# Two adaLN blocks on eight cores: the first attention's half-0 scores through a ring of six PSUM banks, and a reordered rotation

## The chip, the cores and the metric

The kernel runs on all eight cores of one Trainium2 chip. Each core handles one of the eight samples on its own, so there is no communication between cores. The metric is the device time in microseconds of the slowest core. Engines are named as in the profile: PE (TensorE), PEld (its weight load), DVE (VectorE), ACT (ScalarE), POOL (GpSimd), SP (SyncE, which only issues DMAs here).

## The reference, cut to what matters

Each sample is 256 tokens of width 128. Two layers follow one another, each a modulated layer norm, an attention, a second modulated norm and a mixture of experts. Only the first attention is touched. It treats the 256 tokens as one sequence split in two halves of 128 (half 0 and half 1 in the kernel), with 16 heads of width 64:

```python
q = _apply_rope(q, cos, sin); k = _apply_rope(k, cos, sin)      # rotation of queries and keys
scores = einsum('bhid,bhjd->bhij', q, k) / sqrt(D)
kerple = -softplus(log_p) * log1p(softplus(log_a) * |i - j|)    # a table per head and distance
combined = concat([scores, kerple], heads)                      # 32 channels per (i, j)
refined = gelu(combined @ w1 + b1) @ w2 + b2                    # an MLP over the heads
scores = scores + kerple + refined, causal mask, softmax over j, @ v, @ w_o
```

## The kernel before, in words

Every engine has its own instruction list, written out by hand in one order; engines meet only through semaphores. The lists are in the functions under `build` (POOL from line 1533, ACT from 1582, DVE from 1654, PE from 1878, SP from 1499). What the change touches lies in the first attention, class `Attention0`, and in the stretch from about 9 to 31 us.

Heads are handled in four quads (g = 0 to 3) for each half h. For a quad the work runs through four engines:

- **P(h,g)**, `pe_project`, L454: four 128x128 matmuls on PE (eight passes in the trace) put the queries and keys of the quad into one of two PSUM banks (0 and 1, by g % 2). It may start when the product of two quads earlier has been read (`rope_parts`).
- **The rotation product**, `dve_rope`, L467: one DVE instruction of 128x1024 multiplies the bank with the cosine and sine tables into one of two buffers `parts`. It waits for P(h,g), and for the rotation sums of two quads earlier (`rope_done`).
- **The rotation sums**, `pool_rope`, L475 and L476: two POOL instructions of 128x256, a subtraction and an addition of parts, write the rotated `qk`.
- **S(h,g)**, `pe_score`, L499: the score matmuls on PE, sixteen passes for half 0. For half 0 all four quads write the same four banks 4 to 7 (`quad_ps[1]`), one bank per head, so S(0,g) waits until ACT has copied the quad before (`s_act`).
- **The score copy**, `act_scores`, L517: for half 0 one ACT instruction of 128x512 scales and copies the four banks into `scores`.

PE issues these in the order P(0,0), P(0,1), P(0,2), S(0,0), P(0,3), S(0,1), P(1,0), S(0,2), P(1,1), S(0,3). Then come five matmuls on zeros that keep PE busy (`keep_warm`, L138, ten passes), and then the steps of the MLP over the heads. There are six low steps n = 0 to 5 for half 0: T(n) transposes score blocks on PE (L564); ACT (`act_ta`, L574) and DVE (`dve_tb`, L579) each copy one half of the result to SBUF; H(n) is the hidden layer on PE (L592), ACT applies gelu (L600), L(n) is the output layer on PE (`pe_logits`, L608), and DVE (`dve_logits`, L621 and L622) adds the table `add_tab` and takes row maxima. The PSUM banks of T are a ring of three, so T(3) waits for the DVE logits of step 0. P(1,2) and P(1,3) with their rotations, and two parts of the modulation matmuls (L1426), lie between these steps.

Two tables are finished on DVE. `dve_mix_table` (L406) scales the mix table, and when it is done SP issues six DMAs (`sp_windows`, L430) that lay windows of it into the operands of H. In the DVE list it stands between the products of (0,0) and (0,1). `dve_add_table` (L409, then L412) scales the add table and adds bias and mask; it stands after the products of (1,0) and (1,1), ahead of the copy for T(0). Its end (`tabs` at 2), with the last modulation matmul, also releases SP to load the expert weights.

The tight waits of PE in this stretch are these:

```python
pe.wait_ge(self.rope_done, QUADS * h + g + 1)   # pe_score
if h == 0:
    since(pe, self.s_act, g)
```

Of the kernel before, what the change touches and what calls it, by code (L numbers as in the profile page):

```python
# [298 lines left out]
class Attention0:  # L299
# [3 lines left out]
    def __init__(self, k, norms):  # L303
# [43 lines left out]
        (self.proj_done, self.rope_parts, self.rope_done, self.s_done, self.s_act, self.s_dve, self.v_done,  # L347
         self.v_out) = (sem(f"a0_{n}") for n in ("proj", "rope_parts", "rope", "s", "s_act", "s_dve", "v", "v_out"))
# [109 lines left out]
    def dve_rope(self, dve, h, g):  # L458

        at = QUADS * h + g  # L460
        if g == 0:
            dve.wait_ge((self.rope_loaded0, self.rope_loaded1)[h], 16)
        dve.wait_ge(self.proj_done, at + 1)
        since(dve, self.rope_done, at - 1)
        tables = self.rope[:, h].unsqueeze(2).broadcast_to([P, 2, 4, P])
        places = self.proj_ps[g % 2].rearrange("p (n t) -> p n t", n=4).unsqueeze(1).broadcast_to([P, 2, 4, P])
        dve.tensor_tensor(self.parts[:, g % 2], places, tables, ALU.mult).then_inc(self.rope_parts, 1)  # L467

    def pool_rope(self, pool, h, g):

        pool.wait_ge(self.rope_parts, QUADS * h + g + 1)
# [3 lines left out]
        pool.tensor_tensor(turned[:, low], by_cos[:, low], by_sin[:, high], ALU.subtract)  # L475
        pool.tensor_tensor(turned[:, high], by_cos[:, high], by_sin[:, low], ALU.add).then_inc(self.rope_done, 1)  # L476

    def score_banks(self, h, g):

        return self.quad_ps[1 if h == 0 else g % 2]  # L480

    def pe_score(self, pe, h, g):

        pe.wait_ge(self.rope_done, QUADS * h + g + 1)
        if h == 0:
            since(pe, self.s_act, g)
        elif g == 0:
            pe.wait_ge(self.logit_out, sum(len(s) for s in STEPS[:STEPS_LOW - 2]))
            pe.wait_ge(self.rope_parts, HALVES * QUADS)
        elif g == 1:  # L490
            pe.wait_ge(self.logit_out, UPB)
        else:
            pe.wait_ge(self.s_act, QUADS + g - 1)
            pe.wait_ge(self.s_dve, g - 1)
        for kb in range(h + 1):
            for half in range(2):
                for hh in range(4):
                    r = slice(32 * hh, 32 * hh + 32)
                    mm = pe.matmul(self.score_banks(h, g)[:, hh, P * kb:P * kb + P], self.qk[r, 4 * g + 2 + half, tokens(kb)],  # L499
                                   self.qk[r, 4 * g + half, tokens(h)], start=(half == 0), stop=(half == 1),  # L500
                                   skip_group_check=True)
        mm.then_inc(self.s_done, 1)
# [3 lines left out]
    def score_parts(self, h, g, first, count):  # L506

        runs = slice(P * h // RUN, (P * h + P * (h + 1)) // RUN)
        dst = self.scores[:, runs, 4 * g + first:4 * g + first + count, :].rearrange("p g h i -> p h g i")
        src = self.score_banks(h, g)[:, first:first + count, 0:P * (h + 1)].rearrange("p h (g i) -> p h g i", i=RUN)  # L510
        return dst, src

    def act_scores(self, act, h, g):

        act.wait_ge(self.s_done, QUADS * h + g + 1)
        dst, src = self.score_parts(h, g, 0, 4 - 2 * h)
        act.activation(dst, src, ACT.Copy, scale=D0 ** -0.5).then_inc(self.s_act, 1)  # L517

    def dve_scores(self, dve, g):

# [4 lines left out]
    def pe_values(self, pe, n):  # L525
        if n == 0:
            pe.wait_ge(self.v_loaded, 16)
            pe.wait_ge(self.s_act, 2 * QUADS - 1)
# [26 lines left out]

    def pe_transpose(self, pe, n):
        if n == 0:
            pe.wait_ge(self.s_act, QUADS)
        if n == STEPS_LOW:
            pe.wait_ge(self.s_act, 2 * QUADS)  # L560
# [51 lines left out]
    def dve_logits(self, dve, n):  # L612

        if n == 0:
            dve.wait_ge(self.zeroed, self.ZEROED)
        keys = unit_keys(STEPS[n][0])
        dve.wait_ge(self.logit_done, n + 1)
        for i, u in enumerate(STEPS[n]):
            off, _ = unit_columns(u)
            c0 = L - IG - IG * u  # L620
            dve.memset(self.wait_cell[:, u:u + 1], 0.0)  # L621
            dve.tensor_tensor_reduce(self.probs[:, off:off + keys], self.step_ps(n)[:, i * keys:i * keys + keys],  # L622
                                     self.add_tab[:, c0:c0 + keys], 1.0, 3.0 * NEG, ALU.add, ALU.max,
                                     self.top[:, spot(u)]).then_inc(self.logit_out, 1)
# [833 lines left out]
def build(nc, k):  # L1458
# [75 lines left out]
    def _(pool):  # L1534
# [8 lines left out]
        a0.pool_future(pool)  # L1543
        for h in range(HALVES):
            for g in range(QUADS):
                a0.pool_rope(pool, h, g)
        for g in range(GROUPS // 2):
            a0.pool_shift(pool, g)
        for g in range(GROUPS // 2 + 1):
# [105 lines left out]
    def _(dve):  # L1655
# [17 lines left out]
        a0.dve_softplus(dve)  # L1673
        norms[1].dve_scale(dve, AT_A0, hx(1))
        norms[1].dve_modulate(dve, AT_A0, hx(1), 0, 0)
        a0.dve_rope(dve, 0, 0)
        a0.dve_mix_table(dve)
        for g in range(1, QUADS):
            a0.dve_rope(dve, 0, g)
        a0.dve_rope(dve, 1, 0)  # L1680
        a0.dve_rope(dve, 1, 1)
        a0.dve_add_table(dve)

        a0.dve_tb(dve, 0)
        for n in range(STEPS_LOW):
            if n + 1 < STEPS_LOW:
                a0.dve_tb(dve, n + 1)
            if n < 2:
                a0.dve_rope(dve, 1, n + 2)
            if n >= 1:  # L1690
                a0.dve_logits(dve, n - 1)
            if n == 2:
# [186 lines left out]
    def _(pe):  # L1879
# [15 lines left out]
        for g in range(QUADS):  # L1895
# [293 lines left out]
```

## Time and profile before

| | |
|---|---|
| median of 3 runs | 238.08 us (237.58 to 238.31) |
| the profiled execution's own time | 240.51 us |
| its span, on the slowest core (core 4) | 238.7 us |
| spans of the eight cores | 234.3 to 238.7 us |
| mean granted PE clock of the cores | 0.991 to 1.000 |
| PE busy | 219.5 us, 92% of the span |
| PEld busy | 192.2 us, 81% |
| DVE busy | 158.0 us, 66% |
| ACT busy | 110.6 us, 46% |
| POOL busy | 67.1 us, 28% |

The busy shares are averages over stages that have different limits. The profile is of one execution on its slowest core; a timeline row gives the start, the length, the engine, the source line, the operation with what it writes and reads, and how many instructions were merged, and in square brackets how long the engine had stood idle before it and what ended that. Matmuls overlap, so two PE rows in sequence may overlap by some 0.1 us although PE is simply busy. "issue" means that the engine waited for nothing that the profile shows.

### The profile page before, as it was taken

The page shows a single profiled execution, that of the slowest core. Times are in us where ns is not written, and L with a number is a line of the kernel's source. Part 1 is how long each engine was busy: PE and PEld are TensorE (multiplying, and loading weights), DVE is VectorE, ACT ScalarE, POOL GpSimd, SP SyncE. Part 2 cuts the span into 40 slices and gives each one's busy share as a digit, 9 for nine tenths or more (in the row PEclk, how much of TensorE's full clock was granted, in tenths as well). Part 3 has the DMA queues.
Part 4 walks back from the last instruction along what each step waited for, and adds up shares of the span by engine and source line. Part 5 has one row for each costly group of instructions (what it writes and reads, how often), then busy time and mean ns, then how long its engine had stood idle before and what let it go on. Part 6 is the DMA issues. An engine that isn't in the chain of part 4 may idle for free.

```text
span 238.7 us, 5289 instructions; the slowest of 8 cores (234.3 to 238.7 us)
## 1 busy us (share of the span) xinstructions
PE 219.5 (92%) x1887; PEld 192.2 (81%) x1887; DVE 158.0 (66%) x619; ACT 110.6 (46%) x289; POOL 67.1 (28%) x109
## 2 busy tenths in 40 slices
PE   8998988699898987899999989999969999999994
PEld 7987945464686666899999978888768999999994
DVE  2387576367846689647787754573657687777874
ACT  6522233248622492202125554576451566655662
POOL 4578333001520622203010000021314154523540
PEclk9999999999999999999999999999997999999999
DMA  6869999400600069996000013000000000000000
GB/s 178 181 155 203 203 310 340 149 0 4 246 0 1 3 217 296 318 321 258 0 4 0 3 33 143 4 1 0 3 0 0 3 1 3 1 3 1 3 11 11
DMA packets 8361, 21.56 MB, mean 90 GB/s; under 512 B 1712, under 2 KB 6064, under 8 KB 7696
## 3 DMA queue, kind: packets, MB, share of 16 engines
q1 hardware_dynamic: 7616, 20.31, 28.7%
q10 hardware_dynamic: 720, 0.92, 1.6%
q8 instruction: 15, 0.25, 0.4%
q14 instruction: 10, 0.08, 0.1%
HBM read 18.21 MB, written 0.13 MB: 77 GB/s over the span
## 4 chain that ended last, share of the span: by engine, by line
PE 80%; DVE 11%; ACT 3%; issue 3%; POOL 1%; DVEq 0%
PE bank L1314 12%; PE bank L1340 12%; PE bank L821 8%; PE bank L592 7%; PE bank L138 6%; PE bank L608 4%; PE bank L853 4%; PE bank L454 3%; PE bank L499 3%; PE bank L1077 3%; PE bank L1005 2%; PE bank L727 2%; PE bank L564 2%; PE bank L1044 2%; PE bank L741 2%
## 5 line engine op out<-in xcount | busy, mean ns | idle before, releaser
L1324 ACT ACTIVATE scores<-bank,pars 128x128 f32<-128x128 f32 x128 | 36.4, 370 | 27.5 <-PE bank L1314 27.5
L1340 PE MATMUL bank<-e_w,scores 128*128 128x128 f32 x256 | 34.4, 279 | 2.5 <-DVE scores L1368 2.2
L1314 PE MATMUL bank<-scores,e_w 128*128 128x128 f32 x256 | 35.3, 283 | 0.0
L1340 PEld LDWEIGHTS bank<-e_w,scores 128*128 128x128 f32 x256 | 31.5, 194 | 3.1 <-issue 2.6
L1314 PEld LDWEIGHTS bank<-scores,e_w 128*128 128x128 f32 x256 | 32.1, 197 | 0.2 <-issue 0.2
L821 PE MATMUL bank<-qk,e_w 128*128 128x128 f32 (+1 forms) x192 | 26.0, 278 | 0.0
L821 PEld LDWEIGHTS bank<-qk,e_w 128*128 128x128 f32 (+1 forms) x192 | 22.9, 182 | 0.7 <-issue 0.3
L592 PE MATMUL bank<-e_w,mlp_w 128*128 128x256 f32 (+4 forms) x88 | 20.7, 357 | 3.0 <-DVE e_w L579 1.6
L830 ACT ACTIVATE rope_parts<-bank 128x256 f32<-128x256 f32 (+1 forms) x24 | 9.1, 381 | 28.9 <-PE bank L821 24.1
L592 PEld LDWEIGHTS bank<-e_w,mlp_w 128*128 128x128 f32 x88 | 14.1, 189 | 8.1 <-ACT e_w L574 5.4
L574 ACT ACTIVATE e_w<-bank 64x256 f32<-64x256 f32 (+4 forms) x22 | 7.4, 338 | 28.2 <-PE bank L564 28.2
L138 PE MATMUL bank<-spare 128*128 128x128 f32 x96 | 17.1, 322 | 1.0 <-DVE spare L1656 1.0
L186 POOL TENSOR_TENSOR rstd<-var_plus_eps,neg_half 128x1 f32<-128x1 f32 x6 | 3.3, 551 | 47.8 <-DVE var_plus_eps L182 47.8
L1268 POOL TENSOR_SCALAR scores<-scores,pars 128x128 f32<-128x128 f32 x24 | 10.8, 456 | 21.0 <-DVE scores L1275 21.0
L138 PEld LDWEIGHTS bank<-spare 128*128 128x128 f32 x96 | 14.3, 223 | 2.5 <-DVE spare L1656 1.0
L662 POOL TENSOR_TENSOR logits_probs<-logits_probs,inv_row_sum 128x256 f32<-128x256 f32 (+5 forms) x8 | 7.9, 994 | 28.3 <-DVE inv_row_sum L669 28.3
L579 DVE COPY e_w<-bank 64x256 f32<-64x256 f32 (+4 forms) x22 | 8.3, 379 | 10.1 <-PE bank L564 9.7
L1368 DVE SCALAR_TENSOR_TENSOR scores<-bank,r_comb,scores 128x128 f32<-128x128 f32 x30 | 10.5, 349 | 6.3 <-PE bank L1340 5.9
L1029 ACT ACTIVATE logits_probs<-logits_probs 128x128 f32<-128x128 f32 (+1 forms) x32 | 12.3, 445 | 4.5 <-DVE logits_probs L1019 4.4
L600 ACT ACTIVATE hidden<-bank,cols 128x512 f32<-128x512 f32 (+4 forms) x22 | 13.1, 595 | 1.4 <-PE bank L592 1.4
L608 PE MATMUL bank<-hidden,mlp_w 128*64 128x256 f32 (+4 forms) x88 | 12.6, 366 | 0.8 <-ACT hidden L600 0.8
L838 DVE SCALAR_TENSOR_TENSOR rope_parts<-rope_parts,bank 128x256 f32<-128x256 f32 (+1 forms) x24 | 9.9, 414 | 4.9 <-ACT rope_parts L830 4.9
(183 smaller groups left out, 429.4 us busy)
## 6 DMA issues: line engine op xcount, KB each, us to landing
e_w<-in_e_w SPq DMA_DIRECT2D x4, 2048.0 KB, 19.7
e_w<-in_e_w SPq DMA_DIRECT2D x4, 960.0 KB, 11.7
e_w<-kerple_shifted SPq DMA_DIRECT2D x2, 1024.0 KB, 11.7
e_w<-in_w_qk SPq DMA_DIRECT2D x4, 256.0 KB, 6.0
e_w<-in_b_rows SPq DMA_DIRECT2D x1, 1024.0 KB, 5.0
a_w<-in_a_w SPq DMA_DIRECT2D x1, 849.0 KB, 6.5
e_w<-kerple_shifted SPq DMA_DIRECT2D x2, 256.0 KB, 3.8
w_v_o<-in_w_v SPq DMA_DIRECT2D x1, 512.0 KB, 14.8
```

The lines of the kernel that those rows point to most:

```text
L138: pe.matmul((k.spare_ps if bank is None else bank)[:, 0:P], k.spare, k.spare, start=True, stop=True)
L592: mm = pe.matmul(side_by_side(self.hid_ps[n % 2][:, a * w:a * w + w], STEPS[n]), weights, step_columns(values, STEPS[n]), start=True, stop ...
L600: act.activation(self.hid[:, n % 2, 0:2 * w], self.hid_ps[n % 2][:, 0:2 * w], ACT.Gelu, bias=self.cols[:, 3:4])\
L608: mm = pe.matmul(self.step_ps(n)[64 * half:64 * half + 64, 0:w], self.w2, self.hid[:, n % 2, half * w:half * w + w], start=False, stop=Tru ...
L821: mm = pe.matmul(self.up_place(h, u)[:, j, a, :], self.w[:, e, c0:c0 + n], self.xe[:, e, :], start=True, stop=True)
L838: dve.scalar_tensor_tensor(self.linear[0:n, at % 2], self.tanh[0:n, at % 2], 1.0, a[:, :, 0, :], ALU.add, ALU.mult)\
L1029: op = act.activation(self.probs[:, at % self.SLOTS, cols], self.masked[:, at % self.MASKED, cols], ACT.Exp, scale=-1.0, bias=self.low[:, ...
L1268: return eng.tensor_scalar(self.xe[:, g % self.XS, :], src, self.par(l, e), self.par(l, E1 + e), ALU.mult, ALU.add)
L1314: mm = pe.matmul(self.h_ps[g % self.UPS][:, P * fc:P * fc + P], self.w[:, i // HALVES, e, P * fc:P * fc + P], self.xe[:, g % self.XS, :], ...
L1324: op = act.activation(self.hid[:, g % self.HS, fc, :], self.h_ps[g % self.UPS][:, P * fc:P * fc + P], ACT.Gelu, bias=self.par(i // HALVES, ...
L1340: mm = pe.matmul(self.y_ps[g % 2][:, 0:P], self.hid[:, g % self.HS, fc, :], self.w[:, i // HALVES, e, F1 + P * fc:F1 + P * fc + P], start= ...
L1368: dve.scalar_tensor_tensor(dst, y, comb, self.acc, ALU.mult, ALU.add).then_inc(self.tw_done, 1)
```

## The change

Scores of half 0 no longer share four banks. They go through six banks (2 to 7) taken two at a time: pair `(2 * g + pair) % 3` of (4,5), (6,7), (2,3). ACT copies a quad with two instructions of 128x256, one per pair, instead of one of 128x512. S(0,g) waits for the copy of pair 2g - 1 rather than for the whole quad before.

The sums of quad (0,3) move from POOL to DVE, right after the product of (0,3). The mix table is scaled ahead of the product of (0,0) rather than behind it. On DVE the copy for T(0) now stands ahead of the product of (1,1), and the add table goes behind the product of (1,2), ahead of the copy for T(2). On PE P(1,1) moves behind S(0,3), and the `keep_warm` matmuls wait until six pairs are copied, because they write bank 3.

```diff
-        since(dve, self.rope_done, at - 1)
+        since(dve, self.rope_done, self.by_pool(at - 1))
+        if at == self.ROPE_DVE + 2:
+            dve.wait_ge(self.rope_done_dve, 1)
...
+    ROPE_DVE = QUADS - 1
+    def by_pool(self, quads):
+        return quads - (quads > self.ROPE_DVE)
...
+    def dve_rope_sum(self, dve):
+        self.rope_sum(dve, 0, self.ROPE_DVE).then_inc(self.rope_done_dve, 1)
+
+    def pair_banks(self, g, pair):
+        first = (4, 6, 2)[(2 * g + pair) % 3]
+        return self.k.banks[:, BANK * first:BANK * (first + 2)].rearrange("p (n s) -> p n s", n=2)
...
-        pe.wait_ge(self.rope_done, QUADS * h + g + 1)
+        pe.wait_ge(self.rope_done, self.by_pool(QUADS * h + g + 1))
+        if h == 0 and g == self.ROPE_DVE:
+            pe.wait_ge(self.rope_done_dve, 1)
         if h == 0:
-            since(pe, self.s_act, g)
+            since(pe, self.s_act, 2 * g - 1)
...
-        dst, src = self.score_parts(h, g, 0, 4 - 2 * h)
-        act.activation(dst, src, ACT.Copy, scale=D0 ** -0.5).then_inc(self.s_act, 1)
+        for pair in range(2 - h):
+            dst, src = self.score_parts(h, g, 2 * pair, 2)
+            act.activation(dst, src, ACT.Copy, scale=D0 ** -0.5).then_inc(self.s_act, 1)
...
         if n == 0:
-            pe.wait_ge(self.s_act, QUADS)
+            pe.wait_ge(self.s_act, 2 * QUADS)
...
         if n == 0:
             dve.wait_ge(self.zeroed, self.ZEROED)
+            dve.wait_ge(self.tabs, 2)
...
-                a0.pool_rope(pool, h, g)
+                if h > 0 or g != a0.ROPE_DVE:
+                    a0.pool_rope(pool, h, g)
...
-        a0.dve_rope(dve, 0, 0)
         a0.dve_mix_table(dve)
-        for g in range(1, QUADS):
+        for g in range(QUADS):
             a0.dve_rope(dve, 0, g)
+        a0.dve_rope_sum(dve)
         a0.dve_rope(dve, 1, 0)
+        a0.dve_tb(dve, 0)
         a0.dve_rope(dve, 1, 1)
-        a0.dve_add_table(dve)
-
-        a0.dve_tb(dve, 0)
         for n in range(STEPS_LOW):
             if n + 1 < STEPS_LOW:
                 a0.dve_tb(dve, n + 1)
             if n < 2:
                 a0.dve_rope(dve, 1, n + 2)
+            if n == 0:
+                a0.dve_add_table(dve)
...
-        for g in range(2):
-            a0.pe_project(pe, 1, g)
-            a0.pe_score(pe, 0, QUADS - 2 + g)
+        a0.pe_project(pe, 1, 0)
+        a0.pe_score(pe, 0, QUADS - 2)
+        a0.pe_score(pe, 0, QUADS - 1)
+        a0.pe_project(pe, 1, 1)
+        pe.wait_ge(a0.s_act, 2 * QUADS - 2)
         keep_warm(pe, k, 5, b[3])
         a0.pe_transpose(pe, 0)
```

The later counts of `s_act` (for half 1, for the values and for T(6)) are raised by the four extra copies; nothing else in them changes.

## Rows read from the trace of the kernel before

**Rows 1.** Spans and granted clock of single cores.

```profile
core 4: 238.7 us, clock 0.992
core 6: 236.0 us, clock 0.999
```

**Rows 2.** Timeline of PE on core 4, where it stalls in the half-1 scores.

```profile
43.01 1.72 PE L499 MATMUL bank<-qk 32*128 32x128 f32 x50 [1.44 <-issue]
```

**Rows 3.** Chain of work that ended last: start, length, engine, tile, line.

```profile
21.72 1.09 DVE kerple_bias_mask L412
```

**Rows 4.** Timeline of PE, 14 to 31 us.

```profile
14.73 0.73 PE L499 MATMUL bank<-qk 32*128 32x128 f32 x16 [0.43 <-POOL qk L476]
15.39 1.16 PE L454 MATMUL bank<-h,e_w 128*128 128x128 f32 x8
...
18.22 0.73 PE L499 MATMUL bank<-qk 32*128 32x128 f32 x16
18.88 1.16 PE L454 MATMUL bank<-h,e_w 128*128 128x128 f32 x8
19.96 0.73 PE L499 MATMUL bank<-qk 32*128 32x128 f32 x16
20.62 1.38 PE L138 MATMUL bank<-spare 128*128 128x128 f32 x10
21.93 0.43 PE L564 MATMUL bank<-cols,scores 32*128 32x32 f32 x4
23.28 0.68 PE L592 MATMUL bank<-e_w,mlp_w 128*128 128x128 f32 x4 [0.92 <-DVE e_w L579]
...
29.23 0.44 PE L608 MATMUL bank<-hidden,mlp_w 128*64 128x128 f32 x4
...
30.60 0.38 PE L564 MATMUL bank<-cols,scores 96*128 96x96 f32 x2
```

**Rows 5.** Timeline of DVE, 11 to 30 us.

```profile
11.70 1.23 DVE L467 TENSOR_TENSOR e_w<-bank,rope 128x1024 f32<-128x1024 f32 x1 [1.74 <-PE bank L454]
12.84 0.47 DVE L406 TENSOR_SCALAR kerple_shifted<-kerple_shifted,softplus 128x504 f32<-128x504 f32 x1
...
16.58 1.23 DVE L467 TENSOR_TENSOR e_w<-bank,rope 128x1024 f32<-128x1024 f32 x1 [0.67 <-PE bank L454]
...
21.21 0.47 DVE L409 TENSOR_SCALAR kerple_bias_mask<-kerple_bias_mask,softplus 128x504 f32<-128x504 f32 x1
...
22.84 0.29 DVE L579 COPY e_w<-bank 64x128 f32<-64x128 f32 x1
...
25.48 1.23 DVE L467 TENSOR_TENSOR e_w<-bank,rope 128x1024 f32<-128x1024 f32 x1 [0.66 <-PE bank L454]
27.18 0.36 DVE L579 COPY e_w<-bank 64x192 f32<-64x192 f32 x1 [0.48 <-PE bank L564]
28.10 1.23 DVE L467 TENSOR_TENSOR e_w<-bank,rope 128x1024 f32<-128x1024 f32 x1 [0.56 <-PE bank L454]
29.82 0.06 DVE L621 MEMSET wait_cell<- 128x1 f32 x1 [0.49 <-PE bank L608]
```

**Rows 6.** Timeline of POOL, the rotation sums.

```profile
13.01 0.89 POOL L475 TENSOR_TENSOR qk<-e_w 128x256 f32<-128x256 f32 x1 [3.31 <-DVE e_w L467]
...
16.69 0.74 POOL L476 TENSOR_TENSOR qk<-e_w 128x256 f32<-128x256 f32 x1
...
22.23 1.16 POOL L476 TENSOR_TENSOR qk<-e_w 128x256 f32<-128x256 f32 x1
```

**Rows 7.** Timeline of ACT, the mix table and the third score copy.

```profile
10.03 0.70 ACT L366 ACTIVATE kerple_shifted<-e_w,softplus 128x504 f32<-128x504 f32 x1
...
19.01 0.60 ACT L517 ACTIVATE scores<-bank 128x512 f32<-128x512 f32 x1 [1.15 <-PE bank L499]
```

**Rows 8.** Groups by line and shape: busy us, mean ns of one.

```profile
L830 ACT ACTIVATE rope_parts<-bank 128x256 f32<-128x256 f32 x16 | 6.1, 381 | 17.1 <-PE bank L821 17.1
...
L662 DVE TENSOR_TENSOR logits_probs<-logits_probs,inv_row_sum 128x384 f32<-128x384 f32 x1 | 0.6, 559 | 0.0
```

**Rows 9.** Timeline of SP: the mix windows' issue.

```profile
13.34 5.15 SPq L430 DMA_DIRECT2D e_w<-kerple_shifted  x6
```

More of the change, by code:

```diff
@@ L346, in __init__ @@
         self.mix_laid = [sem(f"a0_mix_laid{i}") for i in range(len(self.WINDOWS))]
-        (self.proj_done, self.rope_parts, self.rope_done, self.s_done, self.s_act, self.s_dve, self.v_done,
-         self.v_out) = (sem(f"a0_{n}") for n in ("proj", "rope_parts", "rope", "s", "s_act", "s_dve", "v", "v_out"))
+        (self.proj_done, self.rope_parts, self.rope_done, self.rope_done_dve, self.s_done, self.s_act, self.s_dve, self.v_done,
+         self.v_out) = (sem(f"a0_{n}") for n in ("proj", "rope_parts", "rope", "rope_dve", "s", "s_act", "s_dve", "v", "v_out"))
         (self.t_done, self.ta_out, self.tb_out, self.hid_done, self.gelu_done, self.logit_done, self.logit_out,
@@ L467, in dve_rope, with rope_sum @@
         dve.tensor_tensor(self.parts[:, g % 2], places, tables, ALU.mult).then_inc(self.rope_parts, 1)
-    def pool_rope(self, pool, h, g):
-        pool.wait_ge(self.rope_parts, QUADS * h + g + 1)
+    ROPE_DVE = QUADS - 1
+    def by_pool(self, quads):
+        return quads - (quads > self.ROPE_DVE)
+    def rope_sum(self, eng, h, g):
+        eng.wait_ge(self.rope_parts, QUADS * h + g + 1)
         low, high = slice(0, 4, 2), slice(1, 4, 2)
@@ L474, in pool_rope, with score_place @@
         turned = self.qk[:, 4 * g:4 * g + 4, tokens(h)]
[L475 to L480, printed above, removed]
+        eng.tensor_tensor(turned[:, low], by_cos[:, low], by_sin[:, high], ALU.subtract)
+        return eng.tensor_tensor(turned[:, high], by_cos[:, high], by_sin[:, low], ALU.add)
+    def pool_rope(self, pool, h, g):
+        self.rope_sum(pool, h, g).then_inc(self.rope_done, 1)
+    def dve_rope_sum(self, dve):
[3 more added lines that the diff above has]
+        return self.k.banks[:, BANK * first:BANK * (first + 2)].rearrange("p (n s) -> p n s", n=2)
+    def score_place(self, h, g, hh, kb):
+        cols = slice(P * kb, P * kb + P)
+        return self.pair_banks(g, hh // 2)[:, hh % 2, cols] if h == 0 else self.quad_ps[g % 2][:, hh, cols]
     def pe_score(self, pe, h, g):
-        pe.wait_ge(self.rope_done, QUADS * h + g + 1)
+        pe.wait_ge(self.rope_done, self.by_pool(QUADS * h + g + 1))
+        if h == 0 and g == self.ROPE_DVE:
+            pe.wait_ge(self.rope_done_dve, 1)
         if h == 0:
-            since(pe, self.s_act, g)
+            since(pe, self.s_act, 2 * g - 1)
         elif g == 0:
@@ L492, in pe_score @@
         else:
-            pe.wait_ge(self.s_act, QUADS + g - 1)
+            pe.wait_ge(self.s_act, 2 * QUADS + g - 1)
             pe.wait_ge(self.s_dve, g - 1)
@@ L498, in pe_score @@
                     r = slice(32 * hh, 32 * hh + 32)
-                    mm = pe.matmul(self.score_banks(h, g)[:, hh, P * kb:P * kb + P], self.qk[r, 4 * g + 2 + half, tokens(kb)],
+                    mm = pe.matmul(self.score_place(h, g, hh, kb), self.qk[r, 4 * g + 2 + half, tokens(kb)],
                                    self.qk[r, 4 * g + half, tokens(h)], start=(half == 0), stop=(half == 1),
@@ L509, in score_parts @@
         dst = self.scores[:, runs, 4 * g + first:4 * g + first + count, :].rearrange("p g h i -> p h g i")
-        src = self.score_banks(h, g)[:, first:first + count, 0:P * (h + 1)].rearrange("p h (g i) -> p h g i", i=RUN)
-        return dst, src
+        banks = self.pair_banks(g, first // 2) if h == 0 else self.quad_ps[g % 2][:, first:first + count]
+        return dst, banks[:, :, 0:P * (h + 1)].rearrange("p h (g i) -> p h g i", i=RUN)
     def act_scores(self, act, h, g):
         act.wait_ge(self.s_done, QUADS * h + g + 1)
-        dst, src = self.score_parts(h, g, 0, 4 - 2 * h)
-        act.activation(dst, src, ACT.Copy, scale=D0 ** -0.5).then_inc(self.s_act, 1)
+        for pair in range(2 - h):
+            dst, src = self.score_parts(h, g, 2 * pair, 2)
+            act.activation(dst, src, ACT.Copy, scale=D0 ** -0.5).then_inc(self.s_act, 1)
     def dve_scores(self, dve, g):
@@ L527, in pe_values @@
             pe.wait_ge(self.v_loaded, 16)
-            pe.wait_ge(self.s_act, 2 * QUADS - 1)
+            pe.wait_ge(self.s_act, 3 * QUADS - 1)
             pe.wait_ge(self.s_dve, QUADS - 1)
@@ L557, in pe_transpose @@
         if n == 0:
-            pe.wait_ge(self.s_act, QUADS)
+            pe.wait_ge(self.s_act, 2 * QUADS)
         if n == STEPS_LOW:
-            pe.wait_ge(self.s_act, 2 * QUADS)
+            pe.wait_ge(self.s_act, 3 * QUADS)
             pe.wait_ge(self.s_dve, QUADS)
```

## The prediction

> **What bounds the kernel now.** I began with the spans of the cores, because the metric is the slowest of eight. The profiled core 4 has 238.7 us, the next slowest 236.0 [rows 1]. The timeline of PE shows why: core 4 alone stalls 1.44 us for "issue" in the half-1 scores [rows 2]. The profiled execution took 240.51 us, 1.81 us more than its span; with 1.81 us around it, the 236.0 us of core 6 would give 237.8 us, close to the median of 238.08. So I take the stall as an event of this execution and not of the median. I make the sum on core 4's times, all of which lie before the stall, and set the difference on the median.
>
> Then I read the chain of waits, which in this stretch is mostly PE; the piece that is not, and that the change touches, is the last step of the add table on DVE [rows 3]. The timelines by engine show the stage. From 14.73 us to T(0) PE works without a gap: scores, projections, then ten warming passes [rows 4]. So scores do not wait for their banks today: what S(0,g) waits for is hidden under a projection. The idle time of PE lies ahead of S(0,0) (0.43 us, ended by POOL) and ahead of H(0) (0.92 us, ended by the DVE copy) [rows 4]. DVE has small idle stretches between 25 and 30 us, of 0.48, 0.56 and 0.49 us [rows 5].
>
> **The change part by part.**
>
> *Mix table first.* ACT writes the table by 10.73 [rows 7], and DVE stood idle for 1.74 us up to 11.70 [rows 5]. The scaling takes 0.47 us, so it ends at about 11.3 and costs nothing, with 0.4 us of cover; without cover, up to 0.47 us ahead of everything. What goes is its overlap with the first POOL sum: that took 0.89 us beside it, against 0.74 us for a sum that ran by itself [rows 5, 6]. S(0,0) waited for POOL, so I take -0.16 us, with 0 and -0.30 us as ends (0.30 is how long the scaling lasted after the sum had begun). P(0,2) ends at about 14.3 (14.73 less the idle 0.43) [rows 4], so it allows this. SP issues the mix windows some 2 us before 13.34 [rows 9]; H(0) waited for the DVE copy last and not for a DMA, so that gains nothing.
>
> The Trainium skill (SBUF — State Buffer, Who interferes with whom) says that a VectorE tensor_scalar in a two-port mode and a GpSimd instruction exclude each other for the whole length of the first to start. By this the sum lost the full 0.30 us, and the total below would be 0.14 us lower; the rows show 0.15 to 0.16.
>
> *The ring, the pair copies and S(0,3) moved ahead of P(1,1).* S(0,1) needs one pair: S(0,0) ends at 15.30, ACT takes it 0.06 us later (18.95 to 19.01 [rows 4, 7]), a copy of 128x256 from a bank takes 0.38 us by the nearest row [rows 8], and a handover to PE 0.15 us (23.13 to 23.28 [rows 4, 5]): 15.89. PE comes to it at 16.31, after P(0,3) (1.08 us from start to start, as from 18.88 to 19.96). S(0,2) has the same margin. So up to S(0,2) at 18.06 nothing changes but the -0.16.
>
> S(0,3) now follows S(0,2) at once and needs the first pair of S(0,2), since the ring is full. S(0,2) ends at 18.79, the copy runs from 18.85 to 19.23, and S(0,3) starts at 19.38, where PE would be free at 18.72 (0.66 us after S(0,2), as from 19.96 to 20.62). This is a new PE wait of 0.66 us, with P(1,1), the warming and T(0) behind it. Ends for the copy: 0.30 us (half the old copy) and 0.60 us (the old one whole); I take 0.38, the same shape from the same memory. S(0,3) is 0.58 us earlier than before, but P(1,1), which used to lie ahead of it, now lies behind: S(0,3) 0.66, P(1,1) 1.08, warming 1.31 (20.62 to 21.93). T(0) starts at 22.43, which is 0.50 us later than 21.93.
>
> T(0) also needs all eight copies: 20.11 + 0.06 + 2 x 0.38 + 0.15 = 21.08, covered by P(1,1) and the warming. The warming needs six, at 19.76, and is reached at 21.12.
>
> *Sums of (0,3) on DVE.* The product ends at 16.42 + 1.23 = 17.65 [rows 5]. A DVE instruction with two SBUF operands took 0.56 us for 384 columns [rows 8]; two of these end at 18.77, two at POOL's 0.74 us at 19.13; with the handover 18.92 to 19.28. Both are before 19.38, so the copy decides. The product (1,0) behind them on DVE ends by 20.4, long before T(0)'s copy.
>
> *DVE's copy for T(0) ahead of product (1,1) and add table.* T(0) ends at 22.43 + 0.43 = 22.86. The old copy started at 22.84, 0.48 us after T(0)'s end at 22.36, because the add table stood before it. The new one starts 0.06 us after the end: 22.92 + 0.29 + 0.15 = 23.36 for H(0), against 23.28. So most of the 0.50 us is given back: **+0.08 us**.
>
> The product (1,1) now runs behind this copy, to about 24.4; the copy for T(1), under 0.5 us, is done by 24.9, and DVE waited for P(1,2) until 25.48 anyway [rows 5]. H(1) stands behind P(1,2) on PE, so 0.6 us of cover remain.
>
> *Add table behind product (1,2).* Its two steps take 1.63 us from the first's start to the next instruction (21.21 to 22.84 [rows 5]), less the 0.09 us by which a scaling starts before a product ends (12.84 against 12.93): 1.54 us. The three idle stretches that it now fills before the logits of step 0 sum to 1.53 us. **+0.01 us** at T(3), the first PE instruction that waits for those logits (30.60 [rows 4]). The price assumes the same meeting with POOL as before, where the second step took 1.09 us and POOL's sum beside it 1.16 instead of 0.74 [rows 3, 6]: a DVE product still ends just before, and POOL's sums of it run beside the table. Without that meeting the step would be shorter, but PE's L(0) at 29.23 comes no earlier, so nothing is gained. The table ends at about 28.3; L(0) stands behind the modulation matmuls on PE, so these still release SP's expert loads last.
>
> *Sum.* +0.08 + 0.01 = +0.09 us, in which the first stage's -0.16 is contained. On the profiled execution 240.51 would become 240.6; on the median 238.08 becomes **238.2 us**. With the ends (copy -0.08 to +0.22, POOL -0.14 to +0.16) the difference lies between -0.13 and +0.47 us; with the runs shown at -0.5 to +0.23 around their median, the likeliest case reaches from 237.5 to 238.8.
>
> **The rivals.**
>
> 1. *The ring does let PE run through.* If the first pair of S(0,2) were free by 18.72, T(0) would start at 21.77, its copy end at 22.55 and H(0) start at 22.70: -0.58 us, 237.5 us. For it: S(0,3)'s other input, the DVE sums, can be ready by about then. Against it: ACT took up each score quad only 0.06 us after its last matmul [rows 4, 7], and a copy of 128x256 took 0.38 us [rows 8]; with these the ring has no free pair at 18.72.
>
> 2. *The stall of core 4 is in the usual runs and goes.* SP issues about 2 us earlier, so the DMA queue is ahead by as much at 41 us. If the stall is instructions coming late behind that queue, it can vanish: 238.17 - 1.44 = 236.7 us. Against it: 236.0 + 1.81 explains the median to 0.3 us without it [rows 1, 2].
>
> 3. *The add table loses its meeting with POOL.* DVE has no idle time left between product (1,2) and the logits of step 0. If POOL's second sum of (1,2) goes ahead of the table's last step, that step starts one sum of 0.74 us later [rows 6], and 1.54 + 0.74 - 1.53 = +0.75 us arrive at T(3) and all that follows: with +0.08, 238.9 us. It decides as soon as the table takes more than 1.53 us. For it: the step took 1.09 us for 504 columns, when the 0.56 us for 384 suggest some 0.7, so it has waited there already [rows 3, 8]. Against it: the order in which the two engines come is the one of before.
>
>    The Trainium skill (SBUF — State Buffer, Who interferes with whom) states that a VectorE instruction with two SBUF inputs and a GpSimd one that reads SBUF block each other entirely, whoever starts first holding out. The lengths in rows 3 and 6 agree with such a block, and the rule thus speaks against placing this step beside POOL's sums.
>
> **How the numbers follow.** The forecast gets 0.62, rival 1 0.13, rival 2 0.09, rival 3 0.16. About 0.3% (0.7 us) is what a measurement of this kernel can tell from no change, so "faster" is below 237.4 and "slower" above 238.8. Faster: all of rival 2 (0.09), nearly half of rival 1, which lies just inside the line (0.06), and the low end of the forecast (0.05): 0.20. Slower: rival 3's greater part (0.11) and the high end of the forecast (0.05): 0.16. The rest, 0.64, is no difference. The range reaches over rival 1 and rival 3 and leaves out rival 2: 237.1 to 239.0 us.
>
> **What would show it.** In the profile of the changed kernel: the first POOL sum at about 0.74 us and S(0,0) 0.16 us earlier against the product (0,0); a PE gap of about 0.66 us ahead of S(0,3), ended by ACT; T(0) about 0.5 us later, but its DVE copy starting directly after it, and H(0) within 0.1 us of before; DVE without idle time from product (1,2) to the logits of step 0, and T(3) as late as before. The prediction is wrong if S(0,3) follows S(0,2) without a gap, if S(0,3) waits for DVE, if the table's last step takes well over 1.1 us, or if a stall like that of core 4 turns up on every core or on none and carries the difference.

## The result, and the profile of the changed kernel

The change made the kernel slower. The median went from 238.32 us to 239.72 us over 22 runs of each; the ratio is 1.0053, with an interval of 1.0034 to 1.0072, or 0.8 to 1.7 us. The forecast of 238.2 us and its range up to 239.0 us were too low. The ratio leaves out the few runs in which a die was in its slower state.

The profiled execution took 238.52 us, so it is one of the quicker ones. Spans and granted clocks of its cores:

```profile
core 0: 234.4 us, clock 0.991
core 1: 236.7 us, clock 0.984
core 2: 234.8 us, clock 0.993
core 3: 235.2 us, clock 0.998
core 4: 236.3 us, clock 0.993
core 5: 236.3 us, clock 0.992
core 6: 236.1 us, clock 1.000
core 7: 234.6 us, clock 0.999
```

Before, one core stood far above the rest [rows 1]; now four lie between 236.1 and 236.7 us. The views below give the reasons. First, PE's timeline on core 4 (start, length, operation; in brackets the idle time and what ended it):

```profile
8.37 2.05 PE L454 MATMUL bank<-h,e_w 128*128 128x128 f32 x16
11.74 1.13 PE L454 MATMUL bank<-h,e_w 128*128 128x128 f32 x8 [1.32 <-DVE e_w L469]
13.23 0.73 PE L520 MATMUL bank<-qk 32*128 32x128 f32 x16 [0.37 <-POOL qk L484]
...
16.72 0.73 PE L520 MATMUL bank<-qk 32*128 32x128 f32 x16
18.05 0.73 PE L520 MATMUL bank<-qk 32*128 32x128 f32 x16 [0.59 <-ACT scores L539]
18.70 1.16 PE L454 MATMUL bank<-h,e_w 128*128 128x128 f32 x8
19.70 1.28 PE L138 MATMUL bank<-spare 128*128 128x128 f32 x10
20.91 0.43 PE L586 MATMUL bank<-cols,scores 32*128 32x32 f32 x4
21.90 0.68 PE L614 MATMUL bank<-e_w,mlp_w 128*128 128x128 f32 x4 [0.56 <-DVE e_w L601]
...
27.85 0.44 PE L630 MATMUL bank<-hidden,mlp_w 128*64 128x128 f32 x4
28.22 0.92 PE L614 MATMUL bank<-e_w,mlp_w 128*128 128x192 f32 x4
29.67 0.39 PE L586 MATMUL bank<-cols,scores 96*128 96x96 f32 x2 [0.53 <-DVE row_max L645]
...
42.06 1.72 PE L520 MATMUL bank<-qk 32*128 32x128 f32 x50 [0.59 <-issue]
```

S(0,3) at 18.05 now has an ACT wait of 0.59 us ahead of it. H(0) at 21.90 lost only 0.56 us instead of 0.92 [rows 4], since DVE copies at once. T(3) at 29.67 has an idle time of 0.53 us ahead of it that before did not have. In the half-1 scores there is again a stall for "issue" [rows 2]. DVE on the same core shows where the idle time before T(3) comes from:

```profile
9.97 0.48 DVE L406 TENSOR_SCALAR kerple_shifted<-kerple_shifted,softplus 128x504 f32<-128x504 f32 x1 [0.81 <-ACT kerple_shifted L366]
10.37 2.35 DVE L469 TENSOR_TENSOR e_w<-bank,rope 128x1024 f32<-128x1024 f32 x2
...
21.37 0.29 DVE L601 COPY e_w<-bank 64x128 f32<-64x128 f32 x1 [3.14 <-PE bank L586]
...
25.24 0.47 DVE L409 TENSOR_SCALAR kerple_bias_mask<-kerple_bias_mask,softplus 128x504 f32<-128x504 f32 x1
25.75 1.09 DVE L412 SCALAR_TENSOR_TENSOR kerple_bias_mask<-kerple_bias_mask,cols,e_w 128x504 f32<-128x504 f32 x1
26.87 0.36 DVE L601 COPY e_w<-bank 64x192 f32<-64x192 f32 x1
27.26 1.22 DVE L469 TENSOR_TENSOR e_w<-bank,rope 128x1024 f32<-128x1024 f32 x1
28.46 0.06 DVE L644 MEMSET wait_cell<- 128x1 f32 x1
...
28.99 0.06 DVE L644 MEMSET wait_cell<- 128x1 f32 x1
29.41 0.19 DVE L645 CUSTOM_DVE_ANT_0 logits_probs<-bank,kerple_bias_mask 128x32 f32<-128x32 f32 x1 [0.37 <-issue]
29.53 0.08 DVE L645 DVE_READ_ACCUMULATOR2_ANT row_max<- 128x1 f32 x1
```

From product (1,2) to the logits DVE has no idle time, as forecast. But in the fourth of four equal logits units it stands for 0.37 us and waits for nothing that the profile shows. This row is there on all eight cores. POOL's sums beside this stretch, the first of which answers to the 0.89 us of [rows 6]:

```profile
11.67 0.73 POOL L483 TENSOR_TENSOR qk<-e_w 128x256 f32<-128x256 f32 x1 [2.06 <-DVE e_w L469]
...
25.40 0.90 POOL L483 TENSOR_TENSOR qk<-e_w 128x256 f32<-128x256 f32 x1 [0.99 <-DVE e_w L469]
26.26 1.16 POOL L484 TENSOR_TENSOR qk<-e_w 128x256 f32<-128x256 f32 x1
```

Cores start at different times: product (0,0) starts between 9.60 and 12.15 us before, between 10.14 and 10.84 us after. So from here on a landmark is the time since the start of product (0,0) on the same core. On cores without a stall in PE or a clock fall:

| kernel | T(0) | H(0) | L(0) | T(3) | first value matmul |
|---|---|---|---|---|---|
| before | 10.23 | 11.58 | 17.53 | 18.90 | 31.42 |
| changed | 10.53 | 11.53 | 17.48 | 19.30 | 31.82 |

From the first value matmul to the end an undisturbed core of either kernel takes about 192.45 us. So from product (0,0) on the certain part of the loss is 0.40 us, it arises between L(0) and T(3), and it stays. The rest of the 1.4 us is not on all cores. Counted over the core spans of all runs, the mean rose by 0.64 us (235.21 to 235.85), but the share of core spans above 236.2 us rose from 0.09 to 0.30, and the time is that of the slowest of eight: its span rose from 236.3 to 237.8 us in the median.

These landmarks leave out what lies ahead of product (0,0), and there the mix table, now first on DVE, has a price that core 4 of the kernel before does not show. Core 3 of the kernel before, P(0,0) and P(0,1) in one row on PE, then the product on DVE:

```profile
8.34 2.05 PE L454 MATMUL bank<-h,e_w 128*128 128x128 f32 x16
9.60 1.23 DVE L467 TENSOR_TENSOR e_w<-bank,rope 128x1024 f32<-128x1024 f32 x1 [0.46 <-PE bank L454]
```

Core 4 of the changed kernel has the same PE row at 8.37, but its product comes only at 10.37: DVE waits for ACT to write the table, scales it, and goes on to the product without a pause. From the start of P(0,0) to the product it is 1.24 and 1.27 us on cores 2 and 3 before, and 1.86 to 2.18 us on the six others; in the changed kernel it is 2.00 to 2.16 us on all eight. Over all the profiled executions, 9 of 32 cores with the table behind the product have 1.24 to 1.27 us, and none of the 80 with the table first is under 1.46. So a core on which P(0,0) runs fast loses up to some 0.74 us here. How much of this reaches the slowest core is not shown.

### The profile page after: what moved, and what is told of

Its sections match the earlier page's. It is cut to its first block, busy times and chain, and to the rows that moved or that the text cites. A ratio compares the mean times of both kernels' runs of the same rounds, so it can differ in the third digit from the quotient of the medians.

```text
span 236.7 us, 5293 instructions; the slowest of 8 cores (234.4 to 236.7 us)
## 1 busy us (share of the span) xinstructions
PE 217.3 (92%) x1887; PEld 189.5 (80%) x1887; DVE 158.8 (67%) x621; ACT 110.8 (47%) x293; POOL 65.4 (28%) x107
## 4 chain that ended last, share of the span: by engine, by line
PE 78%; DVE 12%; ACT 3%; issue 3%; POOL 2%; DVEq 0%
PE bank L1363 12%; PE bank L1337 12%; PE bank L844 8%; PE bank L614 6%; PE bank L138 6%; PE bank L630 4%; PE bank L876 4%; PE bank L520 3%; PE bank L454 3%; PE bank L1100 3%; PE bank L750 2%; PE bank L1028 2%; PE bank L586 2%; PE bank L1067 2%; PE bank L764 2%
## 5 line engine op out<-in xcount | busy, mean ns | idle before, releaser
L1363 PE MATMUL bank<-e_w,scores 128*128 128x128 f32 x256 | 34.8, 281 | 2.6 <-DVE scores L1391 2.2
L1337 PE MATMUL bank<-scores,e_w 128*128 128x128 f32 x256 | 34.8, 281 | 0.0
L138 PE MATMUL bank<-spare 128*128 128x128 f32 x96 | 16.4, 314 | 1.0 <-DVE spare L1680 1.0
L138 PEld LDWEIGHTS bank<-spare 128*128 128x128 f32 x96 | 13.8, 216 | 2.4 <-DVE spare L1680 1.0
```

The lines of the kernel that those rows point to most:

```text
L138: pe.matmul((k.spare_ps if bank is None else bank)[:, 0:P], k.spare, k.spare, start=True, stop=True)
L1337: mm = pe.matmul(self.h_ps[g % self.UPS][:, P * fc:P * fc + P], self.w[:, i // HALVES, e, P * fc:P * fc + P], self.xe[:, g % self.XS, :], ...
L1363: mm = pe.matmul(self.y_ps[g % 2][:, 0:P], self.hid[:, g % self.HS, fc, :], self.w[:, i // HALVES, e, F1 + P * fc:F1 + P * fc + P], start= ...
```

## The experiments

The theories, by the letters that some of the expectations use. On the DVE stall: **F**, it belongs to a place in DVE's list of instructions, whatever stands there; **P**, POOL's sums beside the logits make it; **B**, DVE running back to back makes it. On the PE stalls: **Q**, a packet of PE's instructions comes late behind the first experts' weights, which SP now asks for earlier; **C**, they are chance, as frequent as before. On what sets the time at the end: **K**, falls of TensorE's clock on single cores set the slowest core.

**1. Move everything on DVE by 20 places.** Twenty small writes to cells that nobody reads, early in DVE's idle time:

```
         e1.r.pad(dve)
+        for i in range(20):
+            dve.memset(k.pad_cells[:, i:i + 1], 0.0)
```

> The changed kernel with 20 tiny memsets (0.06 us each) added early in DVE's list, where DVE waits for x. In the changed kernel every core has a DVE stall of 0.37 us (issue) in the logits of step 0, which the kernel before has not, and T(3) is 0.40 us later. Theory F (the stall belongs to a place in DVE's instruction list, and the change shifted the list): the stall moves to another instruction 20 or so earlier, where DVE waits anyway, T(3) comes 18.9 us after the product of (0,0) as before the change, and the time falls by 0.4 us. Theory P (POOL's sums of (1,3) hold DVE up) and theory B (DVE runs without idle time there): the stall stays at 0.37 us at the same instruction, T(3) at 19.3 us, no change of the time.

Measured: 239.26 us, ratio 1.0041 (1.0006 to 1.0076). No stall in the logits on any core, though DVE runs back to back and beside POOL as in the changed kernel. T(3) is at 18.88 instead of 19.30 and the first value matmul at 31.40 instead of 31.82, which is before's time. So the whole 0.40 us is this stall, and B falls. DVE has 0.22 us of "issue" ahead of product (1,1) instead, where nobody waits for it. PE still stalled on three cores (1.16, 1.71 and 1.71 us), so the time hardly improved.

**2. Keep POOL away from the logits.** The sums of the last product wait until step 0's logits are out:

```
+                if h == 1 and g == QUADS - 1:
+                    pool.wait_ge(a0.logit_out, UPG)
```

> The changed kernel with POOL's sums of (1,3) held until DVE has finished the logits of step 0, so that POOL is idle beside them. Theory P (POOL's sums hold DVE up): the 0.37 us stall is gone, T(3) comes at 18.9 us after the product of (0,0) instead of 19.3, the time falls by 0.4 us. Theories F and B: the stall stays, T(3) at 19.3.

Measured: 240.12 us, 1.0056 (1.0019 to 1.0093). POOL's sums of (1,3) now come behind these logits (at 31.03 us on core 4). The stall is still there, 0.36 us in the same unit, and T(3) at 19.29. P falls.

**3. The converse: four places in the kernel before.** The same edit with `range(4)`, in the kernel before.

> The kernel before with four tiny memsets early in DVE's list, nothing else. Theory F (a place in DVE's list): the list is shifted about as far as by the change, so the 0.37 us stall turns up in the logits of step 0 here too, or next to them, and T(3) comes up to 0.4 us later than 18.90 us after the product of (0,0). Theory B (DVE must have run without idle time for some 3 us): no such stall, as DVE still waits 0.49 us ahead of these logits, T(3) at 18.90.

One execution, of 241.34 us, above before's median. All eight cores now have a DVE stall that the kernel before did not have. Timeline of DVE, core 0:

```profile
28.86 0.19 DVE L622 CUSTOM_DVE_ANT_0 logits_probs<-bank,kerple_bias_mask 128x32 f32<-128x32 f32 x1
29.33 0.08 DVE L622 DVE_READ_ACCUMULATOR2_ANT row_max<- 128x1 f32 x1 [0.28 <-issue]
```

T(3) went from 18.90 to 19.33 and the first value matmul from 31.42 to 31.86. Nothing in this edit touches PE, POOL, the ring or the add table. Counting DVE's instructions in the trace, the stall stands ahead of the 49th in this kernel, in the changed kernel and in experiments 2 and 8. In the kernel before, the 49th is the copy for T(3), before which DVE waits for PE anyway. So F holds: the place decides, and the change only moved a harmful place out of an idle time and into the logits. Why that place is slow no row shows. That instructions come to DVE in portions, and one came late, is inferred, and the DMA record does not bear it out: on no core of the changed kernel does an instruction packet (queues q8 and q14) start between 26.3 and 30.3 us, while the stalls lie between 28.8 and 29.9.

**4. Hold the first experts' loads until the half-1 scores are done**, in the changed kernel:

```
+        sp.wait_ge(a0.s_done, HALVES * QUADS)
```

> The changed kernel with SP's loads of the first experts' weights held until the last half-1 scores are issued (some 14 us later; they are used 50 us later). Theory Q (the PE stall of 0.3 to 1.4 us in the half-1 scores, on 4 of 8 cores of the changed kernel and 1 of 8 before, is PE's next packet of instructions queued behind the expert weights): no core stalls in these scores, the packet lands on every core by about 31 us, and the median falls by 1 us or so towards 238.7. Theory C (the stall is chance and has nothing to do with these loads): it stays on some cores, and the time does not change.

Measured: 238.52 us, 1.0005 (0.997 to 1.0039). SP issues these loads at 43 us instead of 28, and no core stalls in the half-1 scores. The DVE stall stays at 0.37 us and T(3) at 19.30. The queues explain the PE stall. In the changed kernel, core 5 (which stalled 1.16 us) between 35 and 41 us (packets, MB, share of 16 engines):

```profile
q1 hardware_dynamic: 249, 1.71, 94.4%
q8 instruction: 1, 0.02, 0.9%
```

and core 7 (no stall) between 28 and 35 us:

```profile
q1 hardware_dynamic: 535, 1.72, 101.4%
q8 instruction: 1, 0.02, 1.0%
q14 instruction: 1, 0.01, 0.3%
```

The same kind of packet began on core 7 at 30.4 us, and on core 5 only at 39.7, with the weights filling the engines in between. On the four stalled cores of the changed kernel it began at 38.5 to 39.8 us, on the four others at 30.4 to 31.3; on the stalled core of the kernel before at 40.2. Without the wait, 13 of 64 cores stalled (eight profiled executions, one per kernel); on exactly these 13 the packet began at 38.5 us or later, and each stall ended 2.2 to 2.8 us after that. On the 51 others it began by 35.5 us. With the loads held, 0 of 48 stalled (six executions), and the packet began by 37.3 us on all of them. That is Q's first half, and it is shown. But on 16 of these 48 it began only after 34.8 us, with no weights in the way: something else delays it on some cores, and the weights then make it too late.

Q's second half, that SP asks for the weights earlier, does not hold. The first of these loads is issued 17.57 to 17.59 us after product (0,0) in the changed kernel and 17.62 to 17.64 us after it before. Only the mix windows go out much earlier (at most 0.11 us after product (0,0), against 1.64 us). Kernels with the mix table first stalled on 10 of 32 cores, those with it later on 3 of 32; whether that is more than chance, and by what path, is open.

**5. The mix table alone, first.** In the kernel before, its scaling goes ahead of the first rotation; experiment **6** also holds the loads.

```
-        a0.dve_rope(dve, 0, 0)
         ...
-        for g in range(1, QUADS):
+        for g in range(QUADS):
```

> The kernel before with one part of the change alone: the mix table scaled ahead of the product of (0,0). The first POOL sum falls from 0.89 to 0.73 us and S(0,0) comes 0.16 us earlier after that product; all that follows up to T(0) 0.16 us earlier, H(0) less, since the add table stands before its copy. SP issues the mix windows and what follows 1 to 2 us earlier. Theory Q with the earlier SP queue as its cause: the PE stall in the half-1 scores turns up on more cores than the 1 of 8 before (about 4), and the median rises by up to 1 us. Theory C: no more stalls than before, time unchanged within 0.2 us.

> The kernel before with two edits: the mix table scaled first, and SP's loads of the first experts' weights held until the last half-1 scores are issued. The mix table alone took 0.16 us from every undisturbed core (first value matmul 31.26 us after the product of (0,0) instead of 31.42), but 24% of its core spans lay over 236.2 us against 9% before. Theory Q (the early SP queue puts PE's next instruction packet behind the expert weights): with the loads held no core stalls in the half-1 scores, the first value matmul is at 31.26 us on all cores, the share over 236.2 us falls under 9%, and the time is 0.2 to 0.8 us below that of before. Theory C (chance): the share stays at a quarter, the time is that of before or more.

Measured: 239.02 us, 1.0018 (0.9987 to 1.005), and 237.73 us, 0.9993 (0.9968 to 1.0018). In both, every landmark is 0.16 or 0.17 us earlier after product (0,0) than before, up to the first value matmul at 31.26; neither time shows a gain clear of noise. One core of the first stalls in PE (0.90 us), none of the second.

**7. Both cures in the changed kernel**: experiment 1's writes and experiment 4's wait.

> The changed kernel with both suspected costs taken away: 20 tiny memsets early in DVE's list (theory F: no 0.37 us stall in the logits of step 0) and the expert loads held (theory Q: no PE stall in the half-1 scores). If these two are the whole loss of the change, the first value matmul comes 31.40 us after the product of (0,0) on all cores, 0.02 us ahead of before, no core's clock falls at 30 us, and the time is that of before within 0.2 us or, as the change's kernel then lacks the rare stall of before, up to 0.5 us less. If a third cost is hidden in the change, it stays slower than before by 0.3 us or more.

Measured: 238.09 us, 0.9989 (0.9959 to 1.0018). The mean of the core spans is 235.02 us, against 235.46 with the DVE stall removed, 235.49 with the PE stalls removed, and 235.85 with neither. So removing the one takes off 0.39 us, the other 0.36, both together 0.83: more than the 0.64 us by which the mean had risen. By the spread of the runs each of these means is uncertain by about 0.1 us. With both stalls gone the change is not measurably slower than before, so they account for the loss as far as these runs can tell.

**8. The mix table back to its old place**, in the changed kernel.

```
+        a0.dve_rope(dve, 0, 0)
         ...
-        for g in range(QUADS):
+        for g in range(1, QUADS):
```

> The changed kernel with the mix table back behind the product of (0,0). The first POOL sum takes 0.89 us again and S(0,0) to T(3) come 0.16 us later after that product. DVE's list is as long as in the changed kernel, so the 0.37 us stall stays. SP issues its windows as late as before: theory Q expects the PE stall in the half-1 scores on fewer cores than in the changed kernel (spans over 237 us on 3% of the cores, not 10%), and a median 0.5 us or so below the changed kernel's in spite of the 0.16; theory C expects the share of the changed kernel and a median 0.16 us above it.

Measured: 238.78 us, 1.0028 (0.9998 to 1.0058). Every landmark is 0.16 or 0.17 us later than in the changed kernel, the DVE stall stays, and one core of eight stalls in PE instead of four.

**9. The old order on PE**, P(1,1) ahead of S(0,3), on top of experiment 7; and **10. DVE's part of the change without the ring**: in the kernel before, the mix table first, T(0)'s copy ahead of product (1,1), the add table behind product (1,2), and the loads held.

```
+        a0.pe_project(pe, 1, 1)
         a0.pe_score(pe, 0, QUADS - 1)
-        a0.pe_project(pe, 1, 1)
```

> The changed kernel with the 20 memsets and the held expert loads, and on PE the old order P(1,1), S(0,3) again; ring, pair copies and DVE sums stay. If the order is what costs, T(0) falls from 10.54 to about 10.07 us after the product of (0,0), H(0) from 11.53 to 11.0 or 11.1, the first value matmul from 31.40 to about 30.9, as in the kernel before with the paying parts. If ring or pair copies cost, T(0) stays over 10.3.

> The kernel before (old ring, old PE order, sums on POOL) with the parts that paid: mix table first, DVE's copy for T(0) ahead of product (1,1) with the add table behind product (1,2), and the expert loads held. If P(1,1) behind S(0,3) is what gives the earlier copy away in the changed kernel, T(0) stays at 10.07 us after the product of (0,0) as with the mix table alone, H(0) comes at 11.0 (not 11.42), T(3) at 18.3 and the first value matmul at 30.85, on every core; no DVE stall in the logits of step 0, since the 49th instruction of DVE is the copy for T(3) again; the time is 0.6 us or more below before. Rival (DVE becomes the bound once PE comes earlier: table and products between T(1) and the logits of step 0 fill DVE): H(0) at 11.0 but T(3) hardly ahead of 18.73, the first value matmul at 31.2.

The landmarks of the two agree within 0.01 us: T(0) 10.07, H(0) 11.07 and 11.06, T(3) 18.41, first value matmul 30.94. One has the ring, the copies by pairs and the last sums on DVE, the other has not: these three are worth nothing either way from product (0,0) on. Against experiment 7 (T(0) 10.54, H(0) 11.53, first value matmul 31.40) the old order gains 0.46 us. So P(1,1) behind S(0,3) is the one part of the change that costs on PE, and it eats what DVE's new order gains.

The times do not show that gain: 238.37 us, 0.9987 (0.9954 to 1.0019), and 239.43 us, 1.0034 (1.001 to 1.0057), slower. The second has no stall on any core. What it has, and the first on two cores, is a lower clock much later. PE's timeline on core 0:

```profile
172.05 1.06 PE L1341 MATMUL bank<-e_w,scores 128*128 128x128 f32 x8
174.94 1.13 PE L1341 MATMUL bank<-e_w,scores 128*128 128x128 f32 x8 [1.83 <-DVE scores L1369]
...
178.71 3.76 PE L1315 MATMUL bank<-scores,e_w 128*128 128x128 f32 x16
```

and the stretches of the same core (PE, PEld, DVE, ACT and POOL busy, granted clock, DMA share, GB/s):

```profile
174.00:176.00 2.00, 1.06 (x9) 1.03 (x9) 1.53 (x7) 0.00 (x0) 0.54 (x1) 1.00 0.00 0
176.00:178.00 2.00, 1.60 (x9) 1.45 (x8) 1.68 (x7) 0.00 (x0) 0.48 (x1) 0.53 0.00 0
178.00:180.00 2.00, 2.00 (x11) 2.00 (x11) 1.01 (x6) 0.00 (x0) 0.50 (x2) 0.50 0.00 0
```

PE is idle for 1.83 us ahead of the third down-projection of the last experts' layer, then the granted clock is 0.50, which is 1.2 GHz, and 16 matmuls take 3.76 us instead of 2.03. Core 1 has the same idle 1.83 us and keeps 1.00. Against the 192.45 us of an undisturbed core, the way from the first value matmul to the end is 2.4 us longer on cores 0 and 6 and 1.7 on core 5. The fall is in the kernel before as well (3 of 8 cores) and in the changed one (core 1, 1.6 us).

**11 and 12. Fill that idle time.** Six warming matmuls ahead of the third down-projection, on the kernel of experiment 10 and on the kernel before:

```
         e1.pe_down(pe, 1)
+        keep_warm(pe, k, 6, b[2])
         e1.pe_down(pe, 2)
```

> The kernel before with the paying parts (as in before_best) and six warming matmuls more, ahead of the third down-projection of the last expert stage, where PE of every kernel stands idle for 1.8 us (ended by DVE) and where the granted clock then fell to 0.5 on 3 of 8 cores of before_best. That kernel had its first value matmul 0.48 us earlier than before on every core, and yet a median above that of before; theory K: the slowest of the eight cores is one whose clock fell there, so the fall hides the gain. With the idle time filled no core falls there, no core's mean clock is under 0.988, the slowest cores have spans of 235.5 us and the time is 1 to 1.5 us below before (ratio 0.994 to 0.996). If the loss of before_best has another cause, the median stays over that of before.

> The kernel before with nothing but these six warming matmuls. Theory K: the clock falls there on some cores of before too (3 of 8 in its profile, 1.6 us each), and without it the median falls by 0.3 to 0.5 us, the share of cores with a mean clock under 0.988 from 0.16 to under 0.03. If the fall is not what sets the slowest core, the time does not change.

Measured: 237.05 us, 0.9932 (0.9905 to 0.996), and 237.69 us, 0.9978 (0.9954 to 1.0003). Experiment 11, core 0, the place of the fall, in PE's timeline and in the stretches:

```profile
174.39 1.50 PE L138 MATMUL bank<-spare 128*128 128x128 f32 x12
176.38 1.13 PE L1341 MATMUL bank<-e_w,scores 128*128 128x128 f32 x8 [0.49 <-DVE scores L1369]
...
179.12 2.03 PE L1315 MATMUL bank<-scores,e_w 128*128 128x128 f32 x16
```

```profile
176.00:178.00 2.00, 1.24 (x9) 1.04 (x10) 1.51 (x6) 0.00 (x0) 0.54 (x1) 1.00 0.00 0
178.00:180.00 2.00, 1.99 (x18) 2.00 (x19) 1.72 (x9) 0.00 (x0) 0.54 (x2) 1.00 0.00 0
```

No core falls there in the profile of either kernel. Of experiment 11's core spans none is above 236.2 us, and the slowest core is at 235.3 us in the median. K holds for the kernel of experiment 10, and its version with the six matmuls beats both kernels: the ratio to before is worth 1.6 us (1.0 to 2.3), and its median is 2.7 us under the changed kernel's.

## Why the prediction was wrong

**POOL without the mix table beside it: as forecast.** S(0,0) came 2.86 us after product (0,0) instead of 3.03, so -0.17 against -0.16, and the first sum took 0.73 us. Experiments 5 and 8 show the same 0.16 to 0.17 us alone. The Trainium skill (SBUF — State Buffer, Who interferes with whom) has a VectorE instruction in a two-port mode and a GpSimd one lock each other out for the whole of the first. An estimate by that rule is that the sum would have won 0.30 us here, the time for which the scaling outlasted its start; the measured 0.16 or 0.17 us decides.

**The mix table's place: mis-read from one core.** That the scaling "costs nothing, with 0.4 us of cover" rests on core 4, where DVE stood idle for 1.74 us ahead of the product [rows 5]. On cores 2 and 3 it stood idle for 0.67 and 0.46 us, and the product started at 9.80 and 9.60 us, before ACT had written the table at 9.91. Such cores have no cover. They lose up to some 0.74 us ahead of product (0,0), more than the "up to 0.47 us" that I allowed, because DVE also waits for the table.

**The ring and S(0,3): as forecast.** A gap of 0.59 us ended by ACT (0.66 forecast), S(0,3) 0.58 us earlier. That excludes rival 1.

**T(0): mis-sized.** +0.30 us instead of +0.50. From S(0,3) to T(0) I took 0.66 + 1.08 + 1.31 = 3.05 us; the rows have 0.65 + 1.00 + 1.21 = 2.86. The rows from which I took P(1,1) and the warming were of other neighbours. H(0) then came 0.05 us earlier instead of 0.08 later.

**The add table: as forecast.** Step 0's logits began 18.09 us after product (0,0) instead of 18.12. The table's last step took 1.09 us beside POOL's sums of 0.90 and 1.16, the same meeting as before [rows 3, 6], so rival 3 did not happen.

**T(3): the step that failed.** I forecast "+0.01 us at T(3)" and let the logits run as they had. They began on time and lost 0.37 us inside, so T(3) came 0.40 us later, not 0.09. The sum had a term for each instruction that moved on DVE, but none for what is moved by them: two more sums ahead on DVE's list bring a slow place of that list into work on the critical path. Experiments 1 and 3 show both directions. Nothing in the rows of before points at that place, as it lay under a wait.

**The PE stall: taken with the wrong sign.** That it was an event of one execution was fair for the kernel before. In rival 2 I let an earlier SP queue make it vanish. Instead four of eight cores had it. SP's mix windows did go out earlier, but the weights did not, as they wait for the modulation matmuls in either kernel. Experiment 4 shows that the stall needs the weights ahead of PE's instruction packet; why more cores of the changed kernel have it stays open.

**From core to median.** I put the difference of one core on the median of the slowest of eight. A disturbance that strikes a core in some executions adds little to the mean of the cores and much to the slowest: +0.64 us and +1.5 us here. One more such disturbance came with the DVE stall: in five profiled kernels that have it, the clock fell right behind the idle time before T(3) on 7 of 40 cores, in the nine without it on none of 72. Core 4 of the changed kernel:

```profile
28.00:30.00 2.00, 1.47 (x12) 0.89 (x10) 1.25 (x13) 0.00 (x0) 1.44 (x3) 1.00 1.05 294
30.00:32.00 2.00, 2.00 (x8) 1.27 (x8) 1.26 (x16) 0.79 (x2) 0.43 (x2) 0.54 1.06 271
32.00:34.00 2.00, 2.00 (x9) 1.09 (x9) 1.28 (x7) 0.84 (x2) 0.51 (x1) 0.61 1.06 388
34.00:36.00 2.00, 1.79 (x11) 1.16 (x10) 1.79 (x17) 0.92 (x2) 0.00 (x0) 1.00 1.01 284
```

It cost this core about 0.8 us: S(1,0) at 26.97 us from product (0,0), against 26.13 on undisturbed cores.

**Where the gains went.** At H(0), counted from product (0,0), the parts are -0.16 (mix table), -0.36 (DVE's order, experiment 10 against 6: 11.42 to 11.06) and +0.46 (PE's order), in sum -0.06, and -0.05 was measured. The 0.40 us of the DVE stall come after that, and the PE stalls and the table's price ahead of product (0,0) on top.

## What to carry to other kernels

Where instructions are added to or moved on an engine's list, look behind the change for stalls with "issue" on that engine, and move the list by a few harmless instructions before you judge the idea. On several cores, count in how many cores a stall or a clock fall shows, and price it on the slowest one, not on the profiled one. Weight loads are not free while another engine's instructions have to come through the same DMA engines. And look at what lies ahead of a landmark: one that the change itself can move hides a cost, and the idle time of a single core is not the cover of all.

## What was not expected of the hardware

- DVE stood 0.28 to 0.37 us ahead of the 49th instruction of its list, on all eight cores, in the five kernels in which that instruction lay in the logits of step 0. With twenty instructions ahead, the logits ran without a stall, and 0.22 us stood ahead of the 52nd, so the count alone does not fix it.
- One 16 KB packet of queue q8, taken to be PE's instructions, began at 38.5 to 41.6 us on the 13 cores with PE stalls of 0.34 to 1.71 us, and by 35.5 us on the 51 others.
- The granted clock fell to 0.50 behind an idle PE of 0.51 to 0.54 us (7 of 40 cores) and of 1.83 us (3 of 8 in the kernel of experiment 10), but not on every core with the same rows. Why one core falls and its neighbour does not stays open.
